# One-hot tiles of a graph convolution, computed by GpSimd between its gathers

## The diff under test

The loop over the turns of GpSimd's gathers becomes straight code for all 98 quads, in which a gather's index operand is a column of `src_i` itself; the copies into `idx` and their semaphore go. After each gather GpSimd computes `hot` of the same tile with one instruction, 128x64 f32 (the last padding tile, which has no gather, gets its `hot` too). VectorE's instruction for `hot`, one of 128x256 for each quad, goes. TensorE waits on `hots_ready` only ahead of the second product, and on the new `lefts_ready` ahead of the first. GpSimd waits for `sums_mm`, since `hot` of six quads before must have been read.

```diff
--- before.py
+++ after.py
@@ -218,9 +218,9 @@
         edge_in = [sem(f"edge_in{i}") for i in range(ES)]
         dst_in = [sem(f"dst_in{i}") for i in range(ES)]
         win_in = [sem(f"win_in{i}") for i in range(ES)]
-        idx_set = sem("idx_set")
         gath_in = [sem(f"gath_in{i}") for i in range(SL)]
         hots_ready = sem("hots_ready")
+        lefts_ready = sem("lefts_ready")
         z_mm = sem("z_mm")
         z_ready = sem("z_ready")
         exp_ready = sem("exp_ready")
@@ -441,40 +441,26 @@
             pool.wait_ge(idx_in, IDX_LOADS)
             for l in range(2):
 
-                def gather(turn, u):
-
-                    if u % ES == ES - 1 and live(turn, u, 1):
-                        t2, v = at(turn, u, 1)
-                        for w in range(v, v + ES):
-                            if live(t2, w, -SL):
-                                pool.wait_ge(gath_in[w], gathered(l, t2 - 1, w))
-                        nc.gpsimd.tensor_copy(idx[:, v // ES, :], src_i[:, bass.ds((t2 * SL + v) * TQ, ES * TQ)])\
-                            .then_inc(idx_set, 1)
-                    if live(turn, u):
-                        if not live(turn, u, -1):
-                            pool.wait_ge(b_out, 16 * (l + 1) * len(STORES))
-                        m = turn * SL + u + l * QUADS
-                        freed = m - SL + 1
-                        sets = turn * (SL // ES) + u // ES + 1 + l * IDX_SETS
-                        if not isinstance(turn, int):
-
-
-                            freed, sets = pool.to_reg(freed), pool.to_reg(sets)
-                            pool.wait_ge(idx_in, IDX_LOADS)
-                        if live(turn, u, -SL):
-                            pool.wait_ge(z_ready, freed)
-                        if u % ES == 0:
-                            pool.wait_ge(idx_set, sets)
-                        for k in range(TQ):
-                            if isinstance(turn, int) and (SL * turn + u) * TQ + k >= FULL:
-                                continue
-                            nc.gpsimd.indirect_dma_start(
-                                gath[:, u, k, :], None, b_table,
-                                bass.IndirectOffsetOnAxis(ap=idx[:, u // ES, u % ES * TQ + k:u % ES * TQ + k + 1],
-                                                          axis=0)).then_inc(gath_in[u], 16)
+                def gather(n):
+
+                    if n == 0:
+                        pool.wait_ge(b_out, 16 * (l + 1) * len(STORES))
+                    if n >= SL:
+                        pool.wait_ge(z_ready, n - SL + 1 + l * QUADS)
+                        pool.wait_ge(sums_mm, n - SL + 1 + l * QUADS)
+                    for t in range(n * TQ, min(n * TQ + TQ, FULL)):
+                        nc.gpsimd.indirect_dma_start(
+                            gath[:, n % SL, t % TQ, :], None, b_table,
+                            bass.IndirectOffsetOnAxis(ap=src_i[:, t:t + 1], axis=0)).then_inc(gath_in[n % SL], 16)
+                        nc.gpsimd.tensor_scalar(hot[:, n % SL, t % TQ, :], iota_f[:, 0:W], rel[:, t:t + 1], None,
+                                                ALU.is_equal).then_inc(hots_ready, 1)
 
                 def fast():
-                    steps(pool, gather, 1, 0)
+                    for n in range(QUADS):
+                        gather(n)
+                    for t in range(FULL, TILES):
+                        nc.gpsimd.tensor_scalar(hot[:, (QUADS - 1) % SL, t % TQ, :], iota_f[:, 0:W],
+                                                rel[:, t:t + 1], None, ALU.is_equal).then_inc(hots_ready, 1)
 
                 def general():
                     pool.wait_ge(b_out, 16 * (l + 1) * len(STORES))
@@ -588,7 +574,7 @@
 
                     if live(turn, u):
                         m = turn * SL + u + l * QUADS
-                        pe.wait_ge(hots_ready, m + 1)
+                        pe.wait_ge(lefts_ready, m + 1)
                         pe.wait_ge(edge_in[u % ES], loads(l, turn, u))
                         pe.wait_ge(win_in[u % ES], loads(l, turn, u, GQ))
                         if live(turn, u, -2):
@@ -601,6 +587,7 @@
                     if live(turn, u, -2):
                         v = (u - 2) % SL
                         m = turn * SL + u - 2 + l * QUADS
+                        pe.wait_ge(hots_ready, TQ * (m + 1))
                         pe.wait_ge(msg_ready, m + 1)
                         if live(turn, u, -4):
                             pe.wait_ge(acc_done, GQ * (m - 1))
@@ -707,7 +694,7 @@
 
                     if live(turn, u, 4) and live(turn, u, 4 - ES):
                         t2, v = at(turn, u, 4)
-                        act.wait_ge(hots_ready, t2 * SL + v + l * QUADS - ES + 1)
+                        act.wait_ge(lefts_ready, t2 * SL + v + l * QUADS - ES + 1)
                         targets(nc.scalar, t2, v)
                     if not live(turn, u):
                         return
@@ -951,20 +938,13 @@
                         dve.wait_ge(dst_in[v % ES], loads(l, t2, v))
                         if live(t2, v, -ES):
                             dve.wait_ge(z_mm, m - ES + 1)
-                        if live(t2, v, -SL):
-                            dve.wait_ge(sums_mm, m - SL + 1)
                         for g in range(GQ):
                             part = slice(g * TG * P, (g + 1) * TG * P)
-                            nc.vector.scalar_tensor_tensor(left[0:W, v % ES, part], dst_b[:, v % ES, part],
-                                                           target[:, bass.ds(n * GQ + g, 1)],
-                                                           ps_s[u % 2][0:W, ONES:ONES + TG * P],
-                                                           ALU.is_equal, ALU.mult)
+                            one_hot = nc.vector.scalar_tensor_tensor(
+                                left[0:W, v % ES, part], dst_b[:, v % ES, part], target[:, bass.ds(n * GQ + g, 1)],
+                                ps_s[u % 2][0:W, ONES:ONES + TG * P], ALU.is_equal, ALU.mult)
+                        one_hot.then_inc(lefts_ready, 1)
                     add_sums(1)
-                    if live(turn, u, 2):
-                        nc.vector.tensor_tensor(
-                            hot[:, v], iota_f[:, 0:W].unsqueeze(1).to_broadcast((P, TQ, W)),
-                            rel[:, bass.ds(n * TQ, TQ)].unsqueeze(2).to_broadcast((P, TQ, W)),
-                            ALU.is_equal).then_inc(hots_ready, 1)
 
                 def fast():
                     steps(dve, elementwise, 2, 2)
```

## What the kernel has to compute

```python
z = concatenate([x[dst], x[src], edge_attr], axis=-1)          # 50000 x 320
msg = sigmoid(z @ Wf + bf) * softplus(z @ Ws + bs)             # 50000 x 128
summed = segment_sum(msg, dst)                                 # 3125 x 128
cnt = segment_sum(ones(50000), dst)
out = summed / maximum(cnt, 1)[:, None]
x = (out - rmean) * rsqrt(rvar + 1e-5) * gamma + beta + x
```

## The kernel as it stood

| | before |
|---|---|
| time, median of 2 runs | 1088.56 us (1088.18 to 1088.93) |
| time of the profiled execution | 1089.22 us |
| its span | 1087.4 us |
| PE busy (TensorE, matmul) | 831.7 us, 76% |
| DVE busy (VectorE) | 868.9 us, 80% |
| ACT busy (ScalarE) | 589.0 us, 54% |
| POOL busy (GpSimd) | 778.6 us, 72% |
| mean granted clock of TensorE | 0.862 |

### Its profile

How to read it: one execution, slowest core, us unless ns; L and a number is a source line. 1 busy time by engine, 2 the same in 40 slices (tenths; PEclk the granted TensorE clock), 3 DMA queues, 4 the chain that set the end, 5 groups by cost and what they waited for, 6 DMA issues and landing times. The chain is left out here.

```text
span 1087.4 us, 21419 instructions
## 1 busy us (share of the span) xinstructions
PE 831.7 (76%) x3955; PEld 651.2 (60%) x3955; DVE 868.9 (80%) x1785; ACT 589.0 (54%) x876; POOL 778.6 (72%) x864
## 2 busy tenths in 40 slices
PE   3988888788777787878787777776777777767775
PEld 3656676566555666656576655555566556555655
DVE  6869988888878878888798987877787777877785
ACT  4467655656556556555503655555555555555562
POOL 1677777777777777777427777777777777777770
PEclk9999988988889878898798988889877888888886
DMA  5867666666666666666467766666666666666652
GB/s 149 297 188 204 196 184 178 184 178 183 183 183 176 179 177 189 178 184 181 122 204 225 205 184 182 182 180 183 182 175 176 184 181 179 176 182 183 179 160 78
DMA packets 120947, 197.76 MB, mean 182 GB/s; under 512 B 25889, under 2 KB 70486, under 8 KB 120918
## 3 DMA queue, kind: packets, MB, share of 16 engines
q0 software_dynamic: 37536, 102.55, 33.7%
q1 hardware_dynamic: 68182, 69.98, 21.4%
q10 hardware_dynamic: 15200, 24.92, 7.9%
HBM read 182.63 MB, written 14.71 MB: 181 GB/s over the span
## 5 line engine op out<-in xcount | busy, mean ns | idle before, releaser
L471 POOL DMA_INDIRECT work<-b_table,idx x782 | 752.0, 962 | 246.0 <-issue 213.6
L597 PE MATMUL ps_z<-right,left 128*128 128x256 f32 x1568 | 482.6, 462 | 41.6 <-DVE hot L964 38.5
L720 ACT ACTIVATE work<-work 128x1024 f32<-128x1024 f32 x196 | 207.1, 1057 | 432.5 <-DVE work L911 426.7
L597 PEld LDWEIGHTS ps_z<-right,left 128*128 128x128 f32 x1568 | 342.7, 229 | 117.9 <-issue 36.3
L611 PE MATMUL ps_s<-hot,msg 128*128 128x64 f32 x1568 | 249.2, 304 | 187.0 <-DVE msg L930 99.2
L611 PEld LDWEIGHTS ps_s<-hot,msg 128*128 128x128 f32 x1568 | 230.3, 215 | 259.1 <-DVE acc L944 112.3
L911 DVE TENSOR_TENSOR work<-ps_z,work 128x1024 f32<-128x1024 f32 x196 | 239.5, 1222 | 131.4 <-issue 80.9
L920 DVE SCALAR_TENSOR_TENSOR ps_t<-ps_t,work 128x512 f32<-128x512 f32 x196 | 136.7, 697 | 42.3 <-issue 37.7
L958 DVE SCALAR_TENSOR_TENSOR left<-dst_b,target,ps_s 64x256 f32<-64x256 int32 x392 | 168.0, 466 | 2.0 <-issue 1.0
L930 DVE TENSOR_TENSOR msg<-work,ps_t 128x512 f32<-128x512 f32 x196 | 134.9, 688 | 19.2 <-DVE ps_t L920 2.7
L724 ACT ACTIVATE work<-work 128x512 f32<-128x512 f32 x196 | 123.5, 630 | 6.2
(11 more groups left out here) (96 smaller groups left out, 262.0 us busy)
## 6 DMA issues: line engine op xcount, KB each, us to landing
left<-in_edge_t SPq DMA_DIRECT2D x196, 128.0 KB
right<-a_table SPq DMA_DIRECT2D x392, 64.0 KB
dst_b<-in_dst_row ACTq DMA_DIRECT2D x190, 128.0 KB
work<-b_table,idx POOLq DMA_INDIRECT x782
b_table<-work SPq DMA_DIRECT2D x4, 640.0 KB, 3.3
a_table<-work SPq DMA_DIRECT2D x4, 640.0 KB, 4.7
b_table<-node SPq DMA_DIRECT2D x4, 640.0 KB, 3.4
a_table<-node SPq DMA_DIRECT2D x4, 640.0 KB, 4.2
```

What stands on the lines that cost most here:

```text
L471: nc.gpsimd.indirect_dma_start(gath[:, u, k, :], None, b_table, bass.IndirectOffsetOnAxis(ap=idx[:, u // ES, u % ES * TQ + k:u % ES * TQ + ...
L597: mm = nc.tensor.matmul(ps_z[u % 2][:, k, :], left[:, u % ES, k * P:(k + 1) * P], right[:, u % ES, k // TG, :], start=True, stop=True)
L720: nc.scalar.activation(lnz[:, h], z[:, h], ACT.Exp).then_inc(exp_ready, 1)
```

## Measured

Slower: a run takes 31.5% more time than it did.

The changed kernel takes 1432.13 us (1431.6 to 1432.67, two runs) against 1088.56 us. The ratio is 1.315, with a 95% interval from 1.312 to 1.318: slower by 343.6 us.

The account below looks back on a forecast made before the run. GpSimd was taken to set the pace: +47 us for wider gaps between gathers, -4 us for dropped copies, nothing for VectorE's relief or the first product's earlier release, about +43 us, giving 1131 us, range 1060 to 1200 us.

Parts of the forecast that it names:

- What bounds the kernel: In both edge loops GpSimd sets the pace; a tile takes about 1.25 us, 0.95 us gather and 0.30 us issue.
- two signs: GpSimd's gathers, 752.0 us busy plus 246.0 us idle before them, nearly fill the span; VectorE's addition idles 131.4 us.
- the gap between two gathers: In GpSimd's queue, the gap grows from 0.30 to 0.36 us with the one-hot in it, 782 times: +47 us.
- VectorE's relief worth nothing: The change takes 410 ns per quad from VectorE, which is not the pace, so nothing is counted.
- The index copies worth 4 us: On GpSimd the 66 index copies go, about 0.06 us each: -4 us.
- The dearer one: Between gathers, the instruction takes 0.30 us and 0.16 us of issue remain: gap 0.46 us, time about 1210 us.
- The cheaper one: A gather starts right behind a GpSimd computation, issue wholly hidden: gap 0.25 us, 782 times 0.05 us saved, 1046 us.

## Review

### Why the prediction was wrong

The direction was right, and so was the place of the cost, GpSimd's queue; how much of the added work hides there was not. Forecast were 1131 us (1060 to 1200), measured 1432.13 us: +43 us against +343.6 us.

**What bounds the kernel: right.** The forecast said that GpSimd sets the pace, at 0.95 us for a gather and 0.30 us of issue. One of its two signs was weaker than it was read: it took the 131.4 us of idle time ahead of VectorE's addition for waiting on gathered rows, and the profile names the gathers for 32.5 us of it. That GpSimd hardly waits for VectorE to read a slot of the ring shows it better (us in total, times, longest):

```profile
POOL work L471 <- DVE work L911: 2.4, 8, 0.3
```

The main cause of the outcome is that the one-hot stands in this queue at nearly its full length, 782 times: a tile went from 1.25 us to 1.70 us, 0.45 us more for an instruction of 0.47 us. With the one-hots put back on VectorE and the gathers still written out, the kernel took 1081.16 us; with GpSimd computing one-hots that nobody reads, beside that, it took 1450.18 us. Between these two no other engine waits for the added work, so the loss is time in GpSimd's queue.

**The step that failed: the gap between two gathers.** It was to grow from 0.30 us to 0.36 us; it grew to 0.04 + 0.47 + 0.17 = 0.68 us, and the gather after it from 0.95 to 1.03 us. Three terms were too small:

- The one-hot was sized at 0.25 us, by a line through two tensor-scalar instructions of 512 and 256 elements (1649 and 847 ns), which leaves 45 ns for the fixed part. It took 0.469 us, which is 782 x 0.22 = 172 us more. With 16 columns in place of 64 it took 349 ns, so the fixed part is 0.31 us and a column 2.5 ns; with a constant in place of the per-partition scalar it took 387 ns, so 82 ns belong to that operand. The line was drawn through instructions with a constant and far outside the size in question. The trace of before held a better reading: the index copy with 12 elements took 0.20 us, which no fixed part of 45 ns explains.
- Most of it was to hide in the 0.30 us of issue. The index copy had shown what hides: it left 0.16 us of issue behind it. The forecast put 0.36 us for a longer instruction since no semaphore had to be waited for, and so shrank the 0.16 us to 0.11 us. The 0.17 us were there all the same, so the semaphore was not what they were spent on, and 0.04 us stood ahead of the one-hot: 782 x 0.10 = 78 us.
- A gather behind a one-hot is longer. It is 1.03 us for 0.95 us, 54.0 us in all, and was not in the sum. Behind the index copy it was 0.97 us. With the four gathers of a quad ahead of its four one-hots, only the first gather of a quad was long, and the kernel took 1406.69 us.

Together that is 304 us more, on a forecast of +43 us: 347 us, against 343.6 us measured. The Trainium skill, GPSIMD Engine Reference, section Instruction dispatch, says that each GpSimd instruction is pushed to eight cores, looked up in software, and is done when all eight have finished. The run with 16 columns agrees in kind, with 309 ns that do not go with the columns; no run here takes these 309 ns apart.

**VectorE's relief worth nothing: nearly right, by another way.** The forecast counted nothing for the 410 ns a quad taken off VectorE. With no right one-hot anywhere and the gathers written out, the kernel took 1072.11 us, 9.1 us less than with VectorE's. It is no wait that goes; the gathers' busy time falls from 749.7 to 739.8 us. Against +343.6 us that is small, and with the one-hots on GpSimd it is already in the numbers measured. The Trainium skill, SBUF — State Buffer, section Who interferes with whom, says that a VectorE instruction with two SBUF inputs contends with a GpSimd instruction that reads SBUF. VectorE's one-hot has two such inputs, and a gather is given its indices in SBUF. The trace agrees in part: of 210 gathers that ran beside VectorE's one-hot 61 took from 0.99 to 1.20 us, and the others about 0.95 us as without it.

**The index copies worth 4 us: right in kind.** Dropping the 66 copies was to save 4 us. With the gathers written out, their indices read from `src_i` and the one-hot left on VectorE, the kernel was 7.6 us faster than before; no run takes the copies out by themselves.

**The other branches of the forecast.** The dearer one, an instruction of 0.30 us with the whole 0.16 us behind it, a gap of 0.46 us and 1210 us, had the issue right and the instruction still too short. The range ended below it, at 1200 us. The cheaper one, with the issue wholly hidden and 1046 us, did not come about: the issue behind the one-hot only fell from 0.30 to 0.17 us, and the longer gather took back 0.08 us of that.

### What to carry to other kernels

Before work moves to an engine, ask whether that engine sets the pace: 410 ns a quad on VectorE, where it cost 9 us in all, became 4 x 0.47 us a quad in the one queue that sets the pace. Size an instruction by the row nearest to it in size and in kind of operands, and take the small ones for the fixed part; a line through two large ones says little of it. An issue gap between two instructions is not free room: where the trace has one instruction of another kind in such a gap, read from it what is left of the gap and how long the next instruction then is.

### What the runs showed of the hardware

- A gather that follows another takes 0.95 us after 0.30 us of issue; one that follows GpSimd's compare takes 1.03 us after 0.17 us, and one that follows its copy of 128x12 int32 0.97 us after 0.16 us. Behind the compare only some 0.05 us of the 0.30 us were gained.
- GpSimd's compare of 128x64 f32 with a per-partition scalar takes 0.47 us behind a gather, and four in a row take 1.70 us, 0.42 us each. With 16 columns it takes 349 ns, with a constant for the scalar 387 ns.
- VectorE's 128x256 f32 one-hot lengthens some gathers that run beside it, by 9.9 us over the 782, and some of GpSimd's compares, to 0.76 us at most.
- TensorE had the same work in after, and its matmuls 983.5 us for 831.7 us, at a mean granted clock of 0.737 for 0.862 while it waited longer between quads. It is not on the path: it has 2% of the chain.
- With a constant scalar the idle time before the gathers grew from 148.2 to 184.7 us. The gap was 0.27 us behind compares with the constants 4 to 31 and 0.17 us behind the others; no run here says why.
